# A backward-branch hint in every per-engine loop of a two-layer graph network kernel

**Profile.** One profiled execution on the slowest core, in us unless ns is written; L12 is line 12 of the kernel. 1 busy time (PEld: TensorE's weight loads), 2 busy tenths in 40 slices (PEclk: granted clock), 3 DMA queues, 4 the chain that ended last, 5 costly groups with the idle time before them and its releaser, 6 DMA issues. The chain is left out here.

```text
span 4444.7 us, 81037 instructions
## 1 busy us (share of the span) xinstructions
PE 3097.9 (70%) x21106; PEld 2787.1 (63%) x21107; DVE 2091.9 (47%) x7038; ACT 1543.9 (35%) x2899; POOL 3156.4 (71%) x3341
## 2 busy tenths in 40 slices
PE   2577776777777677777467777777777777777764
PEld 1566666666666666666367666666667666667664
DVE  3332322322232232223366666666666666666643
ACT  5132232322333232232233443333334334343324
POOL 0677777777777777777477777777777777777720
PEclk9677776766777676677577887878887878887876
DMA  4555656555655655565344444444444444444423
GB/s 132 161 185 173 191 171 193 174 180 178 190 173 170 193 174 180 179 188 166 85 117 125 118 122 123 121 117 118 122 126 117 117 117 128 120 119 119 121 56 104
DMA packets 418679, 640.50 MB, mean 144 GB/s; under 512 B 114919, under 2 KB 292924, under 8 KB 393406
## 3 DMA queue, kind: packets, MB, share of 16 engines
q1 hardware_dynamic: 291066, 323.79, 25.8%
q0 software_dynamic: 100352, 205.72, 16.8%
q10 hardware_dynamic: 27076, 109.29, 6.0%
HBM read 483.95 MB, written 154.55 MB: 144 GB/s over the span
## 5 line engine op out<-in xcount | busy, mean ns | idle before, releaser
L636 POOL DMA_INDIRECT attention_t<-source_rows,attention_idx x1552 | 1570.4, 1012 | 458.5 <-issue 441.9
L636 POOL DMA_INDIRECT gin_hs<-h_rows,gin_idx x1552 | 1502.9, 968 | 458.4 <-issue 457.7
L774 PE MATMUL gin_sums<-gin_hot,gin_hs 128*128 128x40 f32 x3136 | 525.3, 347 | 342.6 <-DMA gin_hs<-h_rows,gin_idx 338.9
L774 PEld LDWEIGHTS gin_sums<-gin_hot,gin_hs 128*128 128x128 f32 x3136 | 517.1, 262 | 353.3 <-DMA gin_hs<-h_rows,gin_idx 326.2
L1098 PE MATMUL attention_tT_ps<-ident,attention_t 128*128 128x128 f32 x1568 | 374.2, 385 | 373.0 <-ACT attention_t L1189 373.0
L952 DVE TENSOR_TENSOR acc<-acc,gin_sums 128x40 f32 x784 | 154.4, 197 | 929.1 <-PE gin_sums L774 838.6
L763 PEld LDWEIGHTS gin_ew_ps<-gin_w_edge,gin_evT 128*128 128x128 f32 x3136 | 489.0, 232 | 73.5 <-issue 41.5
L1098 PEld LDWEIGHTS attention_tT_ps<-ident,attention_t 128*128 128x128 f32 x1568 | 273.6, 204 | 410.3 <-issue 369.9
L1113 PE MATMUL attention_sc_q<-attention_qw,attention_tT 128*128 x3136 | 510.6, 322 | 1.3
L1113 PEld LDWEIGHTS attention_sc_q<-attention_qw,attention_tT 128*128 128x128 f32 x3136 | 499.4, 242 | 8.8 <-issue 4.7
L763 PE MATMUL gin_ew_ps<-gin_w_edge,gin_evT 128*128 128x128 f32 x3136 | 497.7, 317 | 2.6 <-DVE spot L539 2.4
(11 more groups left out here) (165 smaller groups left out, 4056.8 us busy)
## 6 DMA issues: line engine op xcount, KB each, us to landing
gin_evT<-in_edge_attr_cols SPq DMA_DIRECT2D x98, 1024.0 KB, 6.6
edge_products<-gin_ews ACTq DMA_DIRECT2D x98, 1024.0 KB
attention_ews<-edge_products SPq DMA_DIRECT2D x392, 256.0 KB, 3.9
gin_hs<-h_rows,gin_idx POOLq DMA_INDIRECT x1552
attention_t<-source_rows,attention_idx POOLq DMA_INDIRECT x1552
attention_qw<-qk_cols SPq DMA_DIRECT2D x98, 160.0 KB
attention_cw<-qk_bias_cols SPq DMA_DIRECT2D x98, 132.0 KB
attention_fade<-fades SPq DMA_DIRECT2D x98, 132.0 KB
```

Of the source, the lines that this page charges most:

```text
L636: gp.indirect_dma_start(out=out[:, k, :], out_offset=None, in_=rows[:, :], compute_op=op, in_offset=bass.IndirectOffsetOnAxis(ap=idx[:, k: ...
L774: mm = pe.matmul(sums[j][:, b * WIN:(b + 1) * WIN], hs[bk.k][:, k, :], hot[j][:, k, :], start=(k % SUB == 0), stop=(k % SUB == SUB - 1))
```

**Old kernel.**

| | before |
|---|---|
| median of 3 runs | 4434.57 us |
| profiled execution's own time | 4446.57 us |
| its span | 4444.7 us |
| busy PE / PE weight loads | 3097.9 us (70%) / 2787.1 us (63%) |
| busy DVE / ACT | 2091.9 us (47%) / 1543.9 us (35%) |
| busy POOL | 3156.4 us (71%) |
| instructions (matmuls in PE) | 81037 (21106) |
| mean granted TensorE clock | 0.755 |

**Computes.**

```python
    edge_index = jnp.stack([src, dst])
    h = jnp.maximum(_layernorm(x, axis=-1), 0.0)
    x = x + _L0_gnn_ref(h, src, dst, L0_gnn_eps, L0_gnn_W1, L0_gnn_b1, L0_gnn_W2, L0_gnn_b2)
    h = jnp.maximum(_layernorm(x, axis=-1), 0.0)
    x = x + _L1_gnn_ref(h, edge_index, edge_weight1, edge_attr_128, ...)
...
        msgs = feat[src]
        neigh = jax.ops.segment_sum(msgs, dst, num_segments=N_NODES)
        rst = (1.0 + eps[0]) * feat + neigh
        h = jax.nn.relu(rst @ W1 + b1)
        h = h @ W2 + b2
        return jax.nn.relu(h)
...
        t = jax.nn.gelu(jnp.concatenate([x_j, edge_vector], axis=1) @ Wt + bt, approximate=False)
        q = x_i @ Wq + bq
        k = t @ Wk + bk
        attn = jnp.sum(k * q, axis=-1, keepdims=True)
        attn = attn * edge_type / d_sqrt
        m = jax.ops.segment_max(attn, dst, num_segments=N_NODES)
        e = jnp.exp(attn - m[dst])
        s = jax.ops.segment_sum(e, dst, num_segments=N_NODES)
        a = e / (s[dst] + EPS_SM)
        msg = a * (t @ Wv + bv)
        aggr = jax.ops.segment_sum(msg, dst, num_segments=N_NODES)
        return residual + jax.nn.gelu(aggr, approximate=False)
```

**Change tried.** The loop around a whole sweep, which all engines share, is left alone, and so are the trip counts, the bodies and the place of the loops in the program.

```diff
+def engine_loop(eng, start, end):
+
+
+    return eng.bass.Fori(start, end, engines=[eng.engine], hint_back_edge=True)
+
+
@@ over_chunks
-    with eng.Fori(0, (NCH - PEEL - 2) // 4) as i:
+    with engine_loop(eng, 0, (NCH - PEEL - 2) // 4) as i:
@@ over_stages
-    with eng.Fori(0, (NCH - peel - 2) // 4) as i:
+    with engine_loop(eng, 0, (NCH - peel - 2) // 4) as i:
@@ node_norm
-            with eng.Fori(1, GROUPS // 2) as i:
+            with engine_loop(eng, 1, GROUPS // 2) as i:
-            with v.Fori(1, GROUPS // 2) as i:
+            with engine_loop(v, 1, GROUPS // 2) as i:
-            with act.Fori(1, GROUPS // 2) as i:
+            with engine_loop(act, 1, GROUPS // 2) as i:
```

**After the run.** The edit hardly moved the run time (+0.27%).

| | before | after |
|---|---|---|
| median of 17 runs each | 4431.72 us (4424.42 to 4442.57) | 4443.98 us (4430.64 to 4449.38) |
| ratio | | 1.0027, 95% interval 1.0019 to 1.0035 |
| profiled execution's own time | 4446.57 us | 4448.20 us |

The hint made the kernel slower by 12 us of 4432 us. The profiled execution of the kernel before lasted longer than any of its 17 runs in the table; the two profiles therefore differ by 1.6 us only. What a profile shows here is the mechanism, and the size comes from the repeated runs.

A forecast was written before the change was run, and what follows sets the result against it. GpSimd's serial row gathers were taken to bound both sweeps. A saving of 5 us at the sweep ends, with the announcement's possible 13.5 us expected to be hidden, gave 4430 us, range 4405 to 4446 us.

The forecast's parts named there:

- GpSimd's gathers bound both sweeps: Both sweeps: GpSimd issues row gathers one after the other; with their gaps they fill 3990.2 of 4444.7 us.
- its own jumps were free: GpSimd's 22 + 23 jumps back in the two sweeps are already hidden, so nothing to win on the path.
- the 454 us that the prediction left: Span outside gathers and their gaps: about 454 us remain for the opening, the change of sweep and the end.
- The feared extra cost of the announcement on GpSimd: One more gap of 0.30 us at each of GpSimd's 45 jumps, 13.5 us; expected to be hidden.
- TensorE's waits on issue in the attention transposes: Weight loads of the attention transposes waited 369.9 us on issue, up to 6.3 us at once; part may be jump back.
- The step that failed: Other engines' lost time lies behind the gathers, absorbed by four gather buffers; it comes back only at each sweep's end.
- The term put at minus 5 us: Saved waits where compute engines trail GpSimd, at sweep ends and perhaps node-group loops: 5 to 15 us at most, 5 taken.
- The way to slower: Announcement not hidden on GpSimd, or smoother VectorE work stretching gathers a little: about 4448 us; slower by over 0.2% given 0.17.

**Why the prediction was wrong.**

The prediction forecast a gain of some 5 us, to 4430 us; the hint made the kernel 12 us slower (4443.98 us against 4431.72 us, ratio 1.0027, interval 1.0019 to 1.0035).

The cause of the loss: VectorE's wait at its jump back in the attention sweep fell from 2.7 us to 0.45 us. VectorE is off the path that sets the end, GpSimd's gathers are that path, and VectorE's work then lay at other moments of these gathers, some of which it lengthens. The hint on that one loop alone took 4447.81 us against 4429.41 us (ratio 1.0041, interval 1.0026 to 1.0056). With the hint on VectorE and a standstill of about 2.5 us per loop body of four chunks put back by a chain of register loads, the kernel took 4432.28 us on the same chip (ratio 1.0010, interval 0.9995 to 1.0024). With the hint on every engine but VectorE it took 4440.02 us against 4436.24 us (ratio 1.0009, interval 1.0000 to 1.0018).

- GpSimd's gathers bound both sweeps, and its own jumps were free. This held. No gather waited over 0.6 us before or after, and the gaps stayed at some 458.4 us per sweep. Of the 454 us that the prediction left for the opening, the change of sweep and the end, some 104 us lie in the sweeps after all (in the trace of before they last 2005.0 and 2089.0 us, 4094.0 us instead of 3990.2 us), for the rows that were added up leave out the first 16 gathers of each sweep and the small instruction that opens a chunk; this changes nothing in the outcome. The feared extra cost of the announcement on GpSimd, 13.5 us, did not come: with the hint on GpSimd, ScalarE and SyncE alone the ratio was 0.9997 (0.9986 to 1.0008).
- TensorE's waits on issue in the attention transposes, 369.9 us, were held to be perhaps partly its jump back. They were not. With the hint on TensorE alone they were 367.8 us and the time unchanged (0.9991, interval 0.9980 to 1.0003); with the hint on VectorE alone they fell to 312.2 us. "Issue" there meant only that the profile saw no releaser, and what makes the 312 us that stayed is open. The engine that stalled at its jump was VectorE, in a smaller row that the prediction did not list: 59.5 us in 22 waits.
- The step that failed: what the hint saves "lies behind the gathers, and four gather buffers absorb it", with 5 us to be won at the ends of the sweeps. The buffers do absorb it, and no tail became shorter with VectorE's hint: from the last gather's end to the end of the program it took 182 us on average in the traces in which VectorE stands still at its jump and in those in which it doesn't. But being off the path did not make VectorE neutral, and the prediction put its effect on the gathers' length at nothing in its sum. A gather that begins while a VectorE instruction with two SBUF inputs runs is stretched, to 1.005 us or more instead of 0.95 us (2462 of 2463 such gathers in the eight traces, each ending some 0.82 us behind the instruction). So where VectorE's work lies changes the length of the path. The term put at minus 5 us came out at plus 12 us.
- The way to slower was named, at 4448 us, and VectorE's smoother work stretching the gathers was one of its two causes; the other, an announcement that shows on GpSimd, fell. 4443.98 us was measured, inside the stated range of 4405 to 4446 us. Slower by over 0.2% was given 0.17, while no change was given 0.52. The rows at hand had the reason for more: the gathers of the attention sweep took 1012 ns against 968 ns in the first sweep, 44 ns on each of 1568, some 69 us, so the path was already losing time to the other engines' work.

Shown by runs: that this one loop's hint makes the loss, and that a standstill in its place takes most or all of it away. Shown by traces: that every stretched gather ends at a fixed distance behind a VectorE instruction, but for one or two per sweep one with two SBUF inputs.

Not shown: that the stretched gathers carry the whole 12 us. The pauses ahead of the attention gathers sum to 463 us in all eight traces and the tail behind the last gather is no longer on average, which leaves the length of the gathers. But the traces in which VectorE stands still at its jump and those in which it doesn't differ by only 4 us in the length of the sweep, and one without the hint on VectorE has more stretching in sum than the three with the short jump (105.0 us against 100.1 to 104.4 us).

Left open: why the shift of some 2.3 us at one place in four chunks makes the meetings worse on balance. Per chunk it goes both ways: with the hint on VectorE the third chunk of a body had less stretching (0.8 instead of 1.15 us), the first more (1.14 to 1.33 instead of 0.85 to 1.06 us). Another phase could as well have made the kernel faster. One more thing moves with the loss: TensorE's mean granted clock over the repeated runs was 0.752 to 0.753 in the three kernels with the short jump, and 0.758 to 0.762 in those without it or with the standstill put back. No gather waits for TensorE longer than its usual pause of 0.3 us, but VectorE waits for it, so a slower TensorE could shift VectorE's work as well; whether the lower clock only follows the shift or takes part in the loss, no run separates. In the traces it doesn't decide alone: the one with the most stretching has a higher clock (0.763) than before (0.755).

**What to carry to other kernels.**

An engine that is off the critical path can still be coupled to it: before speeding it up, look whether the instructions of the path change their length with what runs beside them. Here it was what VectorE ran at the moment a gather began. A wait "on issue" names no cause; give the hint to one engine at a time and see which rows move. Here VectorE stalled at its jump and GpSimd bound the kernel, so the hint had no gain to offer; that it gains where the engine that stalls is the one that bounds the kernel is to be expected, and no run here shows it.

**What the runs showed of the hardware.**

The announcement shortens VectorE's jump in the attention sweep, whose body has 434 recorded instructions, from 2.82 us to 0.47 us (mean over 22 jumps, branch end to next instruction in the trace's record of the sequencer), with 141 or 142 code packets instead of 162 or 163 in every kernel that has it on VectorE's attention loop: about one packet fewer per jump. VectorE's jump in the first sweep, with 217 recorded instructions, took 0.21 us without it and 0.18 us with it. The other four engines' jumps in the sweeps took 0.26 us or less on average before and after. The Trainium skill, page "Runtime: NRT & Kernel Launch", section "Instruction fetch mechanics", says that a taken branch to code outside the small window held on the engine stalls for a fetch; VectorE's 2.82 us agree. It gives TensorE a larger store than the others, and TensorE indeed showed no stall at its jump: the hint on TensorE alone left its waits at 367.8 us and the ratio at 0.9991.
